# Recurrent kernel: the passes of the big products as one 128x128 product each, not four of 128x32

**Trace summary.** The page is one execution under the profiler, slowest core; times in us unless marked ns, Lnnn a source line. Parts: engine busy times, 40 slices in busy tenths (PEclk is TensorE's granted clock), DMA queues, the critical chain, the costliest instruction groups (busy, mean ns, idle before and its releaser), DMA issues.

```text
span 1172.2 us, 65584 instructions
## 1 busy us (share of the span) xinstructions
PE 1141.8 (97%) x28912; PEld 898.5 (77%) x28912; DVE 728.3 (62%) x2827; ACT 504.1 (43%) x1549; POOL 769.4 (66%) x636
## 2 busy tenths in 40 slices
PE   5889999999999999999999999999999999999997
PEld 1268888888888888888888888888888888888875
DVE  5556666666666666666666666666666666665543
ACT  1354444443444444444444444444444445444431
POOL 0576767766676776677776676777667777667631
PEclk9899999999999999999999999999999999999999
DMA  9412222222222222222222222222222222211111
GB/s 191 72 32 56 73 68 64 60 68 52 70 66 66 59 73 54 62 69 68 58 70 61 59 71 66 66 57 71 57 62 67 69 59 71 57 33 37 40 39 48
DMA packets 148900, 74.58 MB, mean 64 GB/s; under 512 B 15876, under 2 KB 147080, under 8 KB 148616
## 3 DMA queue, kind: packets, MB, share of 16 engines
q1 hardware_dynamic: 148040, 69.34, 24.8%
q10 hardware_dynamic: 576, 1.05, 0.4%
HBM read 36.77 MB, written 33.55 MB: 60 GB/s over the span
## 4 chain that ended last, share of the span: by engine, by line
PE 92%; DVE 2%; POOL 2%; ACT 1%; issue 1%; DMA 1%; SPq 1%; POOLq 0%; DVEq 0%
PE z L766 37%; PE xw_ps L690 28%; PE y_ps L690 27%; DMA bias_r<-in_L_cond_b_dram 1%; POOL xs L373 0%; SPq L248 0%; POOL x_t L362 0%; DVE h_t L548 0%; POOL wx_lo L356 0%; DVE xmax L445 0%; ACT h_r L292 0%; ACT x_hi L306 0%; POOL o_t L383 0%; ACT x_s L308 0%; POOL xs_lo L378 0%
## 5 line engine op out<-in xcount | busy, mean ns | idle before, releaser
L766 PE MATMUL z<-wh_sb,h_t 128*32 128x128 f32 x16384 | 555.0, 273 | 5.4 <-DVE h_t L548 4.2
L766 PEld LDWEIGHTS z<-wh_sb,h_t 128*32 128x32 f32 x16384 | 493.9, 110 | 78.7 <-issue 14.0
L548 DVE STREAM_TRANSPOSE h_t<-h_r 128x64 f32<-128x64 f32 x1024 | 190.1, 224 | 413.3 <-ACT h_r L292 413.3
L292 ACT ACTIVATE h_r<-z 128x64 f32<-128x64 f32 x1024 | 172.8, 220 | 558.3 <-PE z L766 554.6
L366 POOL TENSOR_TENSOR x_lo<-x_s,x_hi 128x512 f16<-128x512 f32 x124 | 144.4, 1164 | 179.4 <-ACT x_s L308 179.4
L383 POOL TENSOR_TENSOR o_t<-h_t,x_t 128x512 f32<-128x512 f32 x128 | 164.0, 1281 | 109.2 <-DVE h_t L548 89.8
L690 PE MATMUL y_ps<-xs_hi,w_hi 128*32 128x512 f16 x2176 | 224.9, 379 | 0.0
L690 PE MATMUL xw_ps<-x_hi,wx_hi 128*32 128x512 f16 x1984 | 211.6, 379 | 0.0
L690 PE MATMUL xw_ps<-x_lo,wx_hi 128*32 128x512 f16 x1984 | 211.6, 379 | 0.0
L690 PE MATMUL xw_ps<-x_hi,wx_lo 128*32 128x512 f16 x1984 | 211.6, 379 | 0.0
L690 PE MATMUL y_ps<-xs_lo,w_hi 128*32 128x512 f16 x1984 | 211.2, 379 | 0.0
(11 more groups left out here) (80 smaller groups left out, 873.4 us busy)
## 6 DMA issues: line engine op xcount, KB each, us to landing
out_dram<-o_r SPq DMA_DIRECT2D x512, 64.0 KB, 1.8
x_in<-in_x_dram SPq DMA_DIRECT2D x448, 64.0 KB, 2.3
x_in<-in_x_dram SPq DMA_DIRECT2D x16, 256.0 KB, 10.1
w_sb<-in_L_cond_weight_dram ACTq DMA_DIRECT2D x4, 256.0 KB, 4.7
wx_sb<-in_L_cond_Wx_dram SPq DMA_DIRECT2D x4, 256.0 KB, 9.0
wh_sb<-in_L_cond_Wh_dram SPq DMA_DIRECT2D x4, 256.0 KB, 9.2
cond_r<-in_cond_dram SPq DMA_DIRECT2D x4, 16.0 KB, 3.9
bias_r<-in_L_cond_b_dram SPq DMA_DIRECT2D x1, 2.0 KB
```

Source lines behind the costliest of these rows:

```text
L292: nc.scalar.activation(h_r[:, t % 2, at:at + PW], z[t % 2][:, at:at + PW], ACT.Tanh).then_inc(h_done, 1)
L548: nc.vector.transpose(h_t[:, t, PC * part:PC * part + PC].rearrange("p c b -> p (c b)"), h_r[:, t % 2, PW * part:PW * part + PW]).then_inc ...
L766: mm = nc.tensor.matmul(z[t % 2][G * j:G * j + G, 0:128], h_t[:, (t - 1) % STEPS, k], wh_sb[:, k, 128 * j:128 * j + 128], start=False, sto ...
```

**Starting point.**

- time, median of 3 runs: 1173.82 us (1173.81 to 1174.43)
- the profiled execution: 1174.22 us, span 1172.2 us
- granted TensorE clock, mean: 0.996
- TensorE busy, matmuls (PE): 1141.8 us, 97%
- TensorE busy, weight loads (PEld): 898.5 us, 77%
- VectorE, ScalarE, GpSimd busy: 62%, 43%, 66%
- matmuls: 28912
- the chain that ended last: PE 92%: recurrence (L766) 37%, passes (L690) 28% and 27%

**Reference program.**

```python
# x: (32, 512, 512), cond: (32, 512); W0, Wx, Wh: (512, 512); b: (512,)
ys = cond / sqrt(512)
d = rsqrt(einsum('bi,io->bo', ys * ys, W0 * W0) + 1e-8)
x = x + einsum('bsi,io->bso', x * ys[:, None, :], W0) * d[:, None, :]
xw = einsum('ntd,dh->nth', x, Wx) + b
h = cond
for t in range(512):
    h = tanh(xw[:, t] + h @ Wh)
    hs[:, t] = h
out = x + hs
```

**Modification.** The high and low parts of W0 and Wx are stored with the 128 columns of one chunk c (32 of each group j) side by side. A pass is then one matmul, with 128x128 weights, that writes all 128 partitions of the bank. `tile` stays for the float32 products of window 0, and the recurrence and the sums of the maxima keep their 128x32 tiles.

```diff
--- before.py
+++ after.py
@@ -68,10 +68,10 @@
         w0_sq = sb("w0_sq", [128, NC, D])
         wx_sb = sb("wx_sb", [128, NC, D])
         wh_sb = sb("wh_sb", [128, NC, D])
-        w0_hi = sb("w0_hi", [128, NC, D], F16)
-        w0_lo = sb("w0_lo", [128, NC, D], F16)
-        wx_hi = sb("wx_hi", [128, NC, D], F16)
-        wx_lo = sb("wx_lo", [128, NC, D], F16)
+        w0_hi = sb("w0_hi", [128, NC, NC, NJ, G], F16)
+        w0_lo = sb("w0_lo", [128, NC, NC, NJ, G], F16)
+        wx_hi = sb("wx_hi", [128, NC, NC, NJ, G], F16)
+        wx_lo = sb("wx_lo", [128, NC, NC, NJ, G], F16)
         w_s = sb("w_s", [128, 2, D])
 
         cond_r = sb("cond_r", [128, 128])
@@ -197,6 +197,14 @@
         def cols(a):
             return a.rearrange("p t b -> p (t b)")
 
+
+
+        def by_group(w, k):
+            return w[:, k].rearrange("p c j g -> p j c g")
+
+        def in_groups(a):
+            return a.rearrange("p (j c g) -> p j c g", j=NJ, c=NC)
+
         def wait_loaded(eng, m):
 
             if m < 4:
@@ -276,7 +284,7 @@
             def split_w(w, w_sb, w_hi, k, hi_done, scaled_before):
                 if k == 0:
                     act.wait_ge(w_up_done, 1)
-                nc.scalar.activation(w_hi[:, k], w_sb[:, k], ACT.Copy, scale=wup[:, w:w + 1]).then_inc(hi_done, 1)
+                nc.scalar.activation(by_group(w_hi, k), in_groups(w_sb[:, k]), ACT.Copy, scale=wup[:, w:w + 1]).then_inc(hi_done, 1)
 
                 if w == 0:
                     after(act, w0_lo_done, k - 1)
@@ -353,7 +361,7 @@
         def _(pool):
             def w_low(w_hi, w_lo, k, hi_done, lo_done):
                 pool.wait_ge(hi_done, 2 * k + 2)
-                nc.gpsimd.tensor_tensor(w_lo[:, k], w_s[:, k % 2], w_hi[:, k], ALU.subtract).then_inc(lo_done, 1)
+                nc.gpsimd.tensor_tensor(by_group(w_lo, k), in_groups(w_s[:, k % 2]), by_group(w_hi, k), ALU.subtract).then_inc(lo_done, 1)
 
             def sum_x1(m, c):
                 pool.wait_ge(yd_done, NC * m + c + 1)
@@ -690,6 +698,10 @@
                     mm = nc.tensor.matmul(ps[G * j:G * j + G, :], w[:, k, at:at + G], a, start=first, stop=last)
                 return mm
 
+
+            def wide(ps, w, a, c, k, first, last):
+                return nc.tensor.matmul(ps[:, :], w[:, k, c].rearrange("p j g -> p (j g)"), a, start=first, stop=last)
+
             def y_chunk(m, c):
                 ps = y_ps[c % 2]
                 if m == 0:
@@ -706,13 +718,13 @@
                         pe.wait_ge(xs_hi_done, NC * (m - 1) + k + 1)
                         if m == 1:
                             pe.wait_ge(w0_lo_done, k + 1)
-                    tile(ps, w0_lo, xs_hi[:, k], c, k, k == 0, False)
+                    wide(ps, w0_lo, xs_hi[:, k], c, k, k == 0, False)
                     yield
-                    tile(ps, w0_hi, xs_hi[:, k], c, k, False, False)
+                    wide(ps, w0_hi, xs_hi[:, k], c, k, False, False)
                     yield
                     if c == 0:
                         pe.wait_ge(xs_lo_done, NC * (m - 1) + k + 1)
-                    mm = tile(ps, w0_hi, xs_lo[:, k], c, k, False, k == NC - 1)
+                    mm = wide(ps, w0_hi, xs_lo[:, k], c, k, False, k == NC - 1)
                     if k < NC - 1:
                         yield
                 mm.then_inc(y_done, 1)
@@ -744,13 +756,13 @@
                         pe.wait_ge(x1_hi_done, NC * (m - 1) + k + 1)
                         if m == 1:
                             pe.wait_ge(wx_lo_done, k + 1)
-                    tile(ps, wx_lo, x1_hi[:, k], c, k, k == 0, False)
+                    wide(ps, wx_lo, x1_hi[:, k], c, k, k == 0, False)
                     yield
-                    tile(ps, wx_hi, x1_hi[:, k], c, k, False, False)
+                    wide(ps, wx_hi, x1_hi[:, k], c, k, False, False)
                     yield
                     if c == 0:
                         pe.wait_ge(x1_lo_done, NC * (m - 1) + k + 1)
-                    mm = tile(ps, wx_hi, x1_lo[:, k], c, k, False, k == NC - 1)
+                    mm = wide(ps, wx_hi, x1_lo[:, k], c, k, False, k == NC - 1)
                     if k == NC - 1:
                         mm.then_inc(xw_done, 1)
                     yield
@@ -782,7 +794,7 @@
 
             def keep_warm(count):
                 for _ in range(count):
-                    tile(y_ps[0], w0_hi, xs_hi[:, 0], 0, 0, True, True)
+                    wide(y_ps[0], w0_hi, xs_hi[:, 0], 0, 0, True, True)
 
             def fill(n):
                 ahead, nxt = n + 2, n + 1
```

**Effect.** The edit cost 10.0% of the run time.

| | before | after |
|---|---|---|
| time, median of 4 runs each | 1173.82 us | 1290.47 us (1289.11 to 1290.90) |
| ratio, 95% interval | | 1.1002 [1.0987, 1.1017] |
| span of the profiled execution | 1172.2 us | 1287.1 us |
| granted TensorE clock, mean | 0.996 | 0.996 |
| matmuls | 28912 | 19840 |

A forecast was written before the change was run, and what follows sets the result against it. TensorE was taken to bound nearly the whole span; two shape changes a step, 0.36 us if both wait for an empty array, taken as 0.24 us, over 496 steps add 119 us: 1293 us, predicted as 1290 us, range 1200 to 1365 us.

The forecast's parts named there:

- What bounds the kernel: TensorE bounds nearly the whole span; h is turned 0.40 us before the recurrence, so TensorE's order alone sets the 2.17 us step.
- What the change removes: Three of four instructions of a pass, but no array time: 0.215 us either way, at most some nanoseconds a pass.
- The main cause: Array shape changes twice a step, between 128x32 recurrence and whole-array passes; 0.24 us a step, 119 us in all.
- The size of a border: Lost overlap if the array must empty: 0.20 us after the recurrence, 0.16 us before it, 0.36 us a step.
- two thirds of the sum: Share taken of the 0.36 us a step at both shape changes, as record ends are modelled: 0.24 us.
- weight loads are hidden: In the passes, the weight loads of the four 128x32 tiles are hidden; no time was given to them.

**Why the time came out as predicted, and which step was sized wrongly.**

**What bounds the kernel: right.** The prediction said that TensorE's own order sets the step, with h ready 0.40 us before it is needed. After the change h is ready 0.64 us ahead, and the whole cost of the longer step reaches the end: 2.41 us instead of 2.17 us, 0.24 x 496 steps with passes = 119 us, for 117 us measured (1173.82 to 1290.47 us). With whole-array passes only in every second step the kernel took 1232.22 us, half of it. The last window shows the other case. A step there has only the three passes that keep TensorE busy, and h is ready 0.02 us before the recurrence starts (at 1142.61 for 1142.63 us before, at 1257.49 for 1257.51 us after). From one recurrence to the next it is 1.78 us before and 1.79 us after, although the step after has the two changes of array shape (the recurrences alone, before and after):

```profile
1140.85 1.08 PE L766 MATMUL z<-wh_sb,h_t 128*32 128x128 f32 x32
1142.63 1.08 PE L766 MATMUL z<-wh_sb,h_t 128*32 128x128 f32 x32
```

```profile
1255.72 1.08 PE L778 MATMUL z<-wh_sb,h_t 128*32 128x128 f32 x32
1257.51 1.08 PE L778 MATMUL z<-wh_sb,h_t 128*32 128x128 f32 x32
```

**What the change removes: right.** The prediction said that fewer instructions save no array time. A pass starts about 0.22 us after the last one, with four matmuls of 128x32 as with one of 128x128. With the new layout but four matmuls per pass the kernel took 1173.16 us (ratio 1.001 [1.0, 1.0019]), so the layout costs nothing either.

**The main cause, two changes of array shape in every step: right, and shown.** The recurrence keeps its 128x32 tiles, so each step goes from tiles to the whole array and back. Such a place is called a border here. With every third pass alone whole-array, and none beside the recurrence, there were four changes a step and the kernel took 1386.66 us, slower than with all passes whole-array. With the recurrence also turned into whole-array products (with the same 128 moving columns each, no longer h @ Wh), the same passes took 1187.92 us: without the borders 103 of the 117 us are gone. The Trainium skill, TensorEngine Tiling (Array Packing), Key Properties, has a change of tiling mode drain TensorE; the trace agrees that the change costs time, with 0.32 us from start to start at a border of shapes against 0.22 us between equal ones, and does not show whether the array is empty in between.

**The size of a border: the total was right, the way to it was not.** The prediction took how far records overlap at the two borders (0.20 us behind the recurrence, 0.16 us behind the passes), as if the array had to be empty by those records, and then two thirds of the sum, 0.24 us. No row bore the two thirds; that the total came to 0.24 us owes something to luck. Nor do the records bear out a wait for their end, which is modelled: the recurrence starts at 662.29 us while the last pass's record runs to 661.98 + 0.38 = 662.36 us, and the first pass starts at 660.89 us, 0.06 us before the recurrence's records end. From start to start the borders cost 0.10 us where the prediction's bound was 0.16, and 0.13 to 0.14 us where it was 0.20.

**The step that failed: "weight loads are hidden".** The prediction said it of the passes and gave no load a term. It held before, and holds between equal shapes. At a border it does not: in the kernel before the recurrence's first load starts 0.21 us ahead of its matmul, under the last pass; in the kernel after 0.01 us ahead. The size of a border follows the load. With the shapes exchanged (passes tiled, recurrence whole-array, whose float32 load of 128 columns lasts 191 ns) the border into the recurrence cost 0.20 us, against 0.12 us for the load of 110 ns and 0.11 to 0.13 us for 97 ns, and the kernel took 1335.31 us, where borders of 0.105 us would have made 1292. The Trainium skill, TensorE: Matmul & The Clock Gate, Part 2 (What happens when you issue a matmul), lets TensorE pull a weight load ahead of matmuls in flight when it goes to the background weight buffer; the rows show the pull ahead while the shape stays (load at 604.00, matmul at 604.21), though not the buffer, and at a change of shape it is missing (662.28 and 662.29).

**What stays open.** Whether the array empties first and the load merely ends later, or the load alone is what is waited for, can't be told apart: both give the same sum, and no load shorter than 97 ns was tried at a border. That the size follows the load rests in the main on one run, in which the product behind the border also had another width. The start of the kernels differs too. In both, TensorE idles 3.3 us until 48.6 (before) or 48.4 us (after). From 50 to 52 us the granted clock of the profiled execution was then 0.50 before and 1.00 after (1.2 against 2.4 GHz), and the first recurrence began at 57.43 and at 54.67 us. These 2.8 us are in favour of the kernel after, so they hide a little of the borders' cost and make none of it; whether they differ so in every run isn't shown.

**What to carry to other kernels.**

Count changes of array shape, not matmuls. Here four column tiles that already run side by side and one whole-array product take the same array time, but each switch between the two costs about one weight load that nothing hides (0.11 to 0.20 us). The cost reaches the end only where TensorE sets the pace: where the steps wait for h, it disappeared. If one product must stay in tiles and TensorE is the limit, put its neighbours in the same tiles, or turn all of them to the whole array; if both shapes are needed, put the products of one shape together, since half the changes cost half the time. To see it in a trace, look at how far ahead of its matmul a weight load starts, since the busy share of TensorE (97% and 98% here) hides it.

**What the runs showed of the hardware.**

- A border costs the same in either direction for float16 products of 512 columns, 0.32 us from start to start against 0.22 us (the run with every third pass whole-array).
- Where the recurrence's h arrives last (the last window), two borders in a step of 1.79 us cost nothing.
- A float16 load of 128x128 lasts 97 ns in the records, as that of 128x32 does; the float32 load of 128x128 lasts 191 ns, and is still hidden behind 128 moving columns when the shape does not change: the recurrence took 0.89 us in four whole-array products against 0.88 us in sixteen tiled ones. Its eight loads lie within 1.08 us, so their records overlap, and 191 ns is not the time from one load to the next:

```profile
601.49 1.08 PEld L776 LDWEIGHTS z<-wh_sb,h_t 128*128 128x128 f32 x8
```
